# An expert stage written out tile by tile, in place of loops of six tiles

## What was changed

On all five engines the loops of the expert stage are gone, and its 39 tiles are written out. The table values are read one at a time, one for each tile, on TensorE, VectorE and SyncE (SyncE still reads its first six at once). ScalarE and GpSimd read no table. Order of work, semaphores and buffers stay.

```diff
-            with sp.Fori(0, NT // R - 1) as i:
-                row = load_table(SP, first_row[0:1, ds(i * R + R, R)], PADROW)
-                for c in range(R):
-                    load(i, R + c, row[c])
-            row = load_table(SP, first_row[0:1, NT - NT % R:], PADROW)
-            for c in range(NT % R):
-                load(NT // R - 1, R + c, row[c])
+            for j in range(R, NT):
+                load(0, j, load_table(SP, first_row[0:1, j:j + 1], PADROW)[0])
...
-            ex = load_experts(PE, 0, 0, 1)
-            step(0, 1, ex[0])
-            with pe.Fori(0, NT // R) as i:
-                x_turn(i, 3)
-                up(i, 2)
-                ex = load_experts(PE, i, 1, R)
-                down(i, 1, ex[0])
-                for c in range(3, 2 + R):
-                    step(i, c, ex[c - 2])
-            i = NT // R
-            ex = load_experts(PE, i, 1, 2)
-            step(i, 2, ex[0], turn=False)
-            down(i, 2, ex[1])
+            for c in range(1, NT):
+                if c + 1 < NT:
+                    x_turn(0, c + 1)
+                up(0, c)
+                down(0, c - 1, load_experts(PE, 0, c - 1, 1)[0])
+            down(0, NT - 1, load_experts(PE, 0, NT - 1, 1)[0])
...
-            for c in range(U):
+            for c in range(NT - 1):
                 step(0, c)
-            with act.Fori(0, NT // R - 1) as i:
...
+            relu(0, NT - 1)
...
-            ex = load_experts(DVE, 0, 0, R + 2)
+            ex = [load_experts(DVE, 0, c, 1)[0] for c in range(2)]
             weights(0, 0, ex[0])
             weights(0, 1, ex[1])
-            for c in range(R):
-                step(0, c, ex[c], ex[c + 2])
-            with dve.Fori(0, NT // R - 1) as i:
-                ex = load_experts(DVE, i, R, R + 2)
-                for c in range(R, 2 * R):
-                    step(i, c, ex[c - R], ex[c - R + 2])
...
+            for c in range(NT):
+                if c + 2 < NT:
+                    ex.append(load_experts(DVE, 0, c + 2, 1)[0])
+                    weights(0, c + 2, ex[c + 2])
+                result(0, c, ex[c])
...
-            for c in range(R - 1):
+            for c in range(NT - 1):
                 ids(0, c + 1)
                 y_send(0, c)
-            with pool.Fori(0, NT // R - 1) as i:
...
-            y_send(i, NT - R * i - 1)
+            y_send(0, NT - 1)
```

More of the change, by code:

```diff
@@ L569, in down @@
                 mm.then_inc(dn_full, 1)
[L571 to L576, removed]
             pe.wait_ge(tab_done, 1)
@@ L994, in result @@
                 dve.tensor_tensor(yt[:, r, :].unsqueeze(1), y_ps.unsqueeze(1), b2_bc[:, ds(ex, 1), :], ALU.add).then_inc(y_done, 1)
-            def step(i, c, ex, ahead):
-                weights(i, c + 2, ahead)
-                result(i, c, ex)
-            ex = load_experts(DVE, 0, 0, R + 2)
+            ex = [load_experts(DVE, 0, c, 1)[0] for c in range(2)]
             weights(0, 0, ex[0])
             weights(0, 1, ex[1])
-            for c in range(R):
-                step(0, c, ex[c], ex[c + 2])
-            with dve.Fori(0, NT // R - 1) as i:
-                ex = load_experts(DVE, i, R, R + 2)
-                for c in range(R, 2 * R):
-                    step(i, c, ex[c - R], ex[c - R + 2])
[L1010 to L1015, removed]
+            for c in range(NT):
[3 more added lines that the diff above has]
+                result(0, c, ex[c])
             for b in range(B):
@@ L1141, in y_send @@
                 j, u, r, w = tile(i, c)
-                n = j + 1 if isinstance(i, int) else pool.snap(j + 1)
-                pool.wait_ge(id_done, n)
-                pool.wait_ge(y_done, n)
+                pool.wait_ge(id_done, j + 1)
+                pool.wait_ge(y_done, j + 1)
                 pool.reg_add(bound, last, 1)
```

## The program it belongs to

```python
def _L0_ffn_ref(x, Wg, W1, b1, W2, b2):      # T = 2048 tokens, 128 features, 8 experts, 512 hidden, top 2
    gate_logits = xs @ Wg
    weights, sel = jax.lax.top_k(gate_logits, TOP_K)
    weights = jax.nn.softmax(weights.astype(jnp.float32), axis=1).astype(x.dtype)
    h = jax.nn.relu(jnp.einsum('td,edf->etf', xs, W1) + b1[:, None, :])
    out_e = jnp.einsum('etf,efd->etd', h, W2) + b2[:, None, :]
    picked = out_e[sel, tok[:, None]]
    out = jnp.einsum('tk,tkd->td', weights, picked)
...
x = x + jnp.tanh(g_xattn[0]) * _L0_xattn_ref(_layernorm(x, axis=-1), ctx_1024, ...)
x = x + jnp.tanh(g_ffn[0]) * _L0_ffn_ref(_layernorm(x, axis=-1), ...)
```

## Where the time went without the edit

| | us |
|---|---|
| time, median of 3 | 264.84 (264.46 to 265.29) |
| the profiled execution: time | 262.17 |
| the profiled execution: span | 260.3 |
| TensorE matmuls busy, whole span | 188.4 |
| VectorE busy | 153.7 |
| ScalarE busy | 117.4 |
| GpSimd busy | 121.7 |
| first matmul of the expert stage starts | 154.04 |
| last down product of the expert stage starts | 241.59 |

### Its profile

How to read it: one execution, slowest core, us unless ns; L and a number is a source line. 1 busy time by engine, 2 the same in 40 slices (tenths; PEclk the granted TensorE clock), 3 DMA queues, 4 the chain that set the end, 5 groups by cost and what they waited for, 6 DMA issues and landing times.

```text
span 260.3 us, 5360 instructions
## 1 busy us (share of the span) xinstructions
PE 188.4 (72%) x1487; PEld 171.6 (66%) x1488; DVE 153.7 (59%) x520; ACT 117.4 (45%) x330; POOL 121.7 (47%) x225
## 2 busy tenths in 40 slices
PE   0796889999998979888421028979896989799100
PEld 0535789889897969777311028969896989699100
DVE  2579996898998897899887601313231232222055
ACT  1232544664573446345110005656565566556042
POOL 4378124035402864176277711655665565557300
PEclk9999999999999999999755558999999999999955
DMA  6898045027002800010011521121211121210095
GB/s 183 263 341 258 3 142 100 4 82 164 0 4 103 189 13 30 0 44 30 10 51 53 133 64 41 59 55 44 75 44 55 46 71 52 61 34 30 4 314 171
DMA packets 25362, 22.27 MB, mean 86 GB/s; under 512 B 3098, under 2 KB 20720, under 8 KB 25343
## 3 DMA queue, kind: packets, MB, share of 16 engines
q1 hardware_dynamic: 21359, 17.16, 23.5%
q0 software_dynamic: 2272, 4.22, 4.8%
q10 hardware_dynamic: 1712, 0.68, 1.1%
HBM read 14.61 MB, written 7.89 MB: 86 GB/s over the span
## 4 chain that ended last, share of the span: by engine, by line
PE 45%; DVE 26%; issue 10%; DMA 6%; ACT 4%; POOL 4%; DVEq 3%; SPq 1%; POOLq 0%; ACTq 0%
PE sc_ps L557 13%; PE pt_ps L568 13%; DVE smax L890 5%; PE o_ps L492 5%; DVE dif L894 5%; POOL rows_by_expert L1095 4%; PE pt_ps L479 3%; PE sc_ps L516 2%; DVEq L254 2%; DMA ctx_sb<-in_ctx_dram 2%; ACT prob L645 2%; DVE xn L771 2%; PE pt_ps L547 2%; PE m_ps L423 2%; DVE stat L757 2%
## 5 line engine op out<-in xcount | busy, mean ns | idle before, releaser
L713 ACT ACTIVATE dif<-sc_ps,w_now 128x128 f32<-128x128 f32 x156 | 44.6, 368 | 27.8 <-PE sc_ps L557 27.7
L1147 POOL DMA_INDIRECT expert_results<-yt,dest x39 | 38.7, 992 | 39.3 <-DVE yt L994 24.7
L994 DVE TENSOR_TENSOR yt<-pt_ps,b_bc 128x128 f32<-128x128 f32 x39 | 11.4, 291 | 60.6 <-PE pt_ps L568 60.6
L568 PE MATMUL pt_ps<-w_sb,dif 128*128 x312 | 42.0, 277 | 5.6 <-issue 4.9
L557 PE MATMUL sc_ps<-xgT,w_now 128*128 128x128 f32 x312 | 42.8, 282 | 3.4 <-DVE w_now L986 3.3
L568 PEld LDWEIGHTS pt_ps<-w_sb,dif 128*128 128x128 f32 x312 | 37.9, 192 | 7.0 <-issue 6.9
L557 PEld LDWEIGHTS sc_ps<-xgT,w_now 128*128 128x128 f32 x312 | 39.1, 197 | 4.3 <-ACT xgT L704 3.7
L1095 POOL DMA_INDIRECT rows_by_expert<-rows,slot x24 | 23.8, 992 | 30.4 <-DVE slot L881 23.1
L492 PE MATMUL o_ps<-vblk,pT 128*128 128x64 f32 (+1 forms) x320 | 37.5, 272 | 0.0
L492 PEld LDWEIGHTS o_ps<-vblk,pT 128*128 128x128 f32 (+1 forms) x320 | 37.0, 192 | 0.0
L657 ACT ACTIVATE pT<-pt_ps 128x512 f32<-128x512 f32 (+1 forms) x48 | 21.8, 489 | 25.1 <-PE pt_ps L479 24.2
(11 more groups left out here) (141 smaller groups left out, 258.4 us busy)
## 6 DMA issues: line engine op xcount, KB each, us to landing
q_rows<-q_parts_dram SPq DMA_DIRECT2D x12, 256.0 KB, 4.4
xg<-rows_by_expert SPq DMA_DIRECT2D x39, 64.5 KB, 1.8
w_sb<-in_L_ffn_W_dram SPq DMA_DIRECT2D x1, 2048.0 KB, 12.6
w_sb<-in_L_ffn_W_dram SPq DMA_DIRECT2D x4, 512.0 KB, 9.5
kblk<-expert_results SPq DMA_DIRECT2D x4, 512.0 KB, 5.5
q_parts_dram<-q_parts SPq DMA_DIRECT2D x3, 512.0 KB, 2.8
x_sb<-in_x_dram SPq DMA_DIRECT2D x4, 256.0 KB, 7.9
out_dram<-x_sb SPq DMA_DIRECT2D x4, 256.0 KB, 2.5
```

Source lines behind the costliest of these rows:

```text
L568: mm = pe.matmul(y_ps, hT[:, u, k * P:k * P + P], w2_sb[:, ds(ex, 1), k, :], start=k == 0, stop=k == KF - 1)
L713: a = act.activation(hT[:, u, k * P:k * P + P], up_ps[:, u, k * P:k * P + P], ACT.Relu, bias=w1_now[:, u, F + k:F + k + 1])
L1147: pool.indirect_dma_start(out=y_dram, out_offset=bass.IndirectOffsetOnAxis(ap=dest[:, r:r + 1], axis=0), in_=yt[:, r, :], in_offset=None, ...
```

## A guess before measuring

TensorE was taken to set the expert stage's pace. Turns of 10.3 us and 0.7 us of idle time gave 11 us at most; 11 - 1 = 10 us of gain made 254.8 us, with 252.8 to 259.5 us as the range.

## On the chip

Run time went down by 5.0%.

| | before, us | after, us |
|---|---|---|
| time, median of 10 executions each | 265.03 (262.25 to 270.54) | 251.21 (250.01 to 259.19) |
| the profiled execution: time | 262.17 | 251.71 |
| the profiled execution: span | 260.3 | 249.9 |
| first matmul of the expert stage | 154.04 | 154.31 |
| from the second down product to the last but one (36 tiles) | 78.54 | 68.48 |

The ratio after to before is 0.950, 95% interval 0.947 to 0.954: faster, by 13.2 us of 265. This ratio leaves out slow executions, those more than 1.5% above the fastest of the same kernel (three before, two after), while the medians and ranges of the table hold all ten. The two profiled executions differ by less, 10.5 us, and 10.06 of these lie in the 36 tiles between the second down product and the last but one.

A forecast was written before the change was run, and what follows sets the result against it.

The forecast's parts named there:

- The mechanism: Expert stage, loop turns: long table reads on TensorE and VectorE break the flow, costing 10.3 us over 36 tiles.
- a stop: At loop turns: TensorE's down product waits 0.84 us every sixth tile; VectorE's weight copy comes 1.97 us late every other turn.
- The division between engines: TensorE's six-value reads hold the down product every sixth tile; VectorE's eight-value reads hold the up product every other turn.
- The allowance for what replaces the stops: One read a tile, 490 ns on TensorE, hides except 0 to 0.1 us of address work: 0 to 4 us over 37 tiles.
- The stop that was counted ahead of them: 0.7 us of idle time ahead of the down product at 161.31 us, counted into at most 11 us of savings.
- The strongest way to the other side: TensorE's queue reaches reads late, baring 0.9 us on each of 37 tiles: 33 us lost, about 287 us; slower had chance 0.09.
- the 1 us kept back for the reads: Expert stage: the 1 us taken off the 11 us of stops for the new reads, leaving 10 us of expected gain.

The follow-up runs named there:

- the second pair of traces: Kernels before and after, both unchanged, measured again on one chip: 264.85 us before, 252.48 after, ratio 0.954 (0.948 to 0.960); one execution of each profiled.

## Review

### Why the prediction was right or wrong

**The mechanism was right, and it is the main cause of the gain.** The prediction said that the loops' turns cost about 10 us because an engine there reads a run of table values (six on TensorE, 1.47 us; eight on VectorE, 1.9 us at every other turn), and that a read of one value for each tile would hide. The 36 tiles between the second and the last but one down product took 78.54 us before and 68.48 after, 10.06 us less, and that is 97% of the 10.4 us by which the two profiled spans differ, and three quarters of the 13.2 us by which the kernel got faster. The cause is the length of the reads; the loops alone cost nothing. With the code written out but the long reads put back the 36 tiles took 75.32 us, which is 6.84 of the 10.06, and with the loops kept and reads of one value they took 68.49 us, in a kernel whose ratio to the one before (0.949, interval 0.935 to 0.963) is that of the change (0.950). Writing out was not needed for the gain.

**The loops' own part costs time only beside a long read.** The prediction gave the whole of a stop to the reads. With long reads, the loops make each of the five turns 0.5 to 0.7 us longer than written-out code, and the last tiles 0.3: 3.2 us in all, the difference between 75.32 and 78.54. Part of it is idle time that the traces name: TensorE's down product waits 0.2 to 0.5 us longer, and VectorE's weight copy 0.2 to 0.4 us longer where its read is a long one. With reads of one value the loops cost nothing that shows. Which of their instructions take the 0.2 to 0.5 us was not separated. The Trainium skill, "Runtime: NRT & Kernel Launch", section "Instruction fetch mechanics", says that a taken branch whose target lies outside the two pages of instructions at hand stalls the fetch, and gives this as one reason why kernels prefer full unrolling. Whether the branches back of this kernel leave those pages no trace shows; with short reads no stall is seen, 68.49 us in loops against 68.48 written out.

**The division between engines was right in kind.** With TensorE's loop and reads put back alone the 36 tiles took 6.23 us more, with VectorE's alone 4.05. The sum, 10.3 us, is the whole loss. So both engines' reads had to become short: of the 10.06 us, VectorE's alone give 3.8 and TensorE's alone 6.0.

**The allowance for what replaces the stops was too large.** The prediction took 0.49 us for a read of one value, from the first read of the stage, and left 1 us (up to 4) for addresses made behind it. Every later read took 0.30 us on TensorE and VectorE alike, and a tile takes 1.902 us against the 1.895 counted: 0.26 us over the 36 tiles. The stop that was counted ahead of them, 0.7 us, went too: from the first down product to the second it took 2.88 us before and 2.03 after. In the second pair of traces this part did not show (2.57 before, 2.84 after), with TensorE granted half clock there in the kernel after (a down product of 1.91 us in place of 1.19).

**The strongest way to the other side did not happen.** It was that TensorE's queue would reach each read only when the up product was nearly done, and leave 0.9 us bare each time, 287 us in all. In the tile looked at the read starts before TensorE has begun the up product that precedes it in the program: at 180.4 us, against 180.79 for the first matmul of the up product and 181.68 for the down product that needs the value. Not one of the 39 reads shows as idle time ahead of a down product.

**What failed is the step from the profiled execution to the median.** The gain of 10 us was read from a trace whose execution took 262.17 us, and subtracted from a median of 264.84, as if every execution lost the same. The medians differ by 13.8 us (265.03 and 251.21; by the ratio 13.2), and in a second measurement by 12.4. The stage that was forecast gave what was forecast, 10.06 us and then 10.15 in the second pair of traces. The whole profiled executions differ by 10.5 us in the first pair and by 8.9 in the second; it is in part luck that the first comes so close to 10. The profiled execution of the kernel before lay at the low end of its executions, 2.9 us under the median; that of the kernel after lay 0.5 us over its own. The same happened again: 3.2 us under, and 0.3 us over. The 3.6 us between the forecast and 251.21 are these: 2.7 because the forecast started from 264.84 while the trace stood at 262.17, 0.5 because the trace of after stands over its median, and 0.5 because the traces gained 10.5 and not 10, the 1 us kept back for the reads having hardly been needed. What makes the other executions of before longer than the traced ones stays open: each kernel was traced twice, with the same 36 tiles to 0.1 us and the difference ahead of them, but no execution of the kernel before near its median was traced. The range carried doubt mainly about how well the reads would hide, which could make the gain smaller, and allowed only 2 us on the other side; its lower end, 252.8 us, was too high by 1.6.

### What to carry to other kernels

A value that an engine's queue reads into a register costs queue time, and in this kernel the engine's arithmetic stood still only for what the work already queued did not cover. So read little and often where the queue is ahead: 39 reads of 0.30 us on TensorE cost nothing where 8 reads of up to 1.5 us cost 6 us together with their loop, and this loop of six tiles was as good as written-out code once its reads were short. When a forecast is drawn from one trace, set that execution's time beside the median first; where it lies 1% lower, as here, the range must allow for it on both sides.

### What the runs showed of the hardware that was not expected

How long a read takes depends on where in the table it starts, and not only on how many values it reads. VectorE's reads of eight values take 1.86 to 1.91 us from entries 6, 18 and 30 and 0.60 to 0.66 us from entries 12 and 24, in the written-out code as in the loop. Two of the written-out ones, from entries 6 and 12:

```profile
L254 DVEq TENSOR_LOAD <-tile_expert x1: 1866/1866/1866, 169.4 to 169.4; - x1
...
L254 DVEq TENSOR_LOAD <-tile_expert x1: 601/601/601, 182.6 to 182.6; - x1
```

TensorE's reads of six values, all from odd entries, take 1.47 us, close to five or six times the 0.25 to 0.30 us of a single one. The number of the entry alone does not decide it. SyncE's reads of six values from the other table go the other way, 1.28 us from entries 12 and 24 and 0.67 to 0.74 us from entries 6, 18 and 30, and VectorE's last read, three values from entry 36, takes 0.77 to 0.82 us, longer than eight values from entry 12. Where a table lies in memory may count as well; no run moved one, so the rule stays open. The first read of one value on each engine takes longer (495 and 621 ns) than the 38 that follow (about 300 ns).

The granted clock of TensorE also varies from one execution to the next in stretches where the program is the same: 1.00 in one trace and 0.83 in another from 100 to 124 us, with the expert stage reached 5.7 us later. That is more than half of the 10.06 us that the change took out of the 36 tiles, so a single time of a kernel says little here beside the length of one stage in its trace.
